# Expert layer of an audio tower: routing weights read back from DRAM and multiplied in PSUM in place of a selecting matmul, with the up projection three pairs ahead

## The chip, the cores and the metric

The kernel runs on one core of a Trainium2 chip. The metric is the device time of one execution, in microseconds (us); the kernel before takes 3534.96 us, the median of 3 runs (3534.22 to 3535.00). A core has five engines that work side by side, each through its own instructions in order: TensorE (PE, matrix products into PSUM), VectorE (DVE), ScalarE (ACT), GpSimd (POOL) and SyncE (SP, which here issues the DMAs). They wait for one another through semaphores.

## The reference, cut to what matters

The whole is five layers over 4096 tokens of 128 channels: a convolutional stem, a bidirectional state-space mixer, an expert-choice layer, an attention layer, and the expert layer that the change is about. Only the last is touched. For each token it is

```
scores = xf @ w_gate.T                                # 64 experts
top_vals, top_idx = top_k(scores, 6)
comb = zeros(T, 64); comb[t, top_idx] = softmax(top_vals)
x1 = silu(einsum('td,eid->tei', xf, w1))              # 64 inner channels an expert
x3 = einsum('td,eid->tei', xf, w3)
y  = einsum('tei,eid->ted', x1 * x3, w2)
routed = einsum('ted,te->td', y, comb)
shared = silu(xf @ w_sg.T) * (xf @ w_su.T) @ w_sd.T   # 256 inner channels
out = routed + shared                                 # added to the residual
```

The kernel computes every expert for every token and multiplies the inner activations by `comb`, which is zero but for six experts a token.

## The kernel before, in words

`experts_stage` handles the tokens in 8 tiles of 512 (`TILES`, `TOK`). The inner channels of the 64 experts and of the shared part stand side by side: 34 chunks (`CH`) of 128 channels a tile, of which the first 32 (`PAIRS`) hold two experts each and the last two are shared. A number in float32 precision is split into a high part and a remainder, both in a fast format of TensorE, so that every product is three matmuls: high by high, low by high, high by low. For each chunk c the work is:

- PE, `up`: three matmuls into `P1` (L2359 to L2361, gate half), three into `P3` (L2368 to L2370, up half), and for the 32 pairs one more into `PW` (L2376). That one multiplies `pick`, a table of ones that selects two rows, by `parts`, the routing weights split in two; it spreads the two experts' weights over 64 partitions each.
- ACT, `silu` (L2442): silu of `P1` into `s1`.
- DVE, `product` (L2557) and `weigh` (L2565): `hx` = `s1` times `P3`, then `hf` = `hx` times `PW`.
- ACT, `hidden_high` (L2449): the high part `hh` of `hf`. POOL, `hidden_low` (L2310): the remainder `hl`.
- PE, `down`: three matmuls that add to `PO` (L2386 to L2388), the sum of the tile.

All of these buffers are double. PE's order is written out: `up(c + 2)`, then `down(c)`. ACT's is `silu(c + 1)`, then `hidden_high(c)`. Each engine waits in that order, so a late chunk holds back all that stands behind it.

Beside that, each tile prepares the next one's routing: `gate_scores` on PE after c = 8, `gate_top` on DVE after c = 10, `gate_mask` after c = 12, `gate_exp` on ACT after c = 14 (with a load of a function table before and another at the next silu), `gate_weights` on DVE after c = 16, `gate_turn` on PE after c = 18, `gate_copy` on ACT after c = 19 and `gate_split` on DVE after c = 21. At a tile's end ACT copies `PO` (`copy_sum`, L2454), as the first thing of the next tile's turn; PE transposes the copy (`turn`) and DVE adds it to the residual (`final`).

In the first tile the weights arrive as well, in 8 pieces of three arrays. DVE casts each array's piece to its high part (L2542) and subtracts that for the remainder (L2544): pieces 0 and 1 before the first chunk, and pieces 2 to 7 after the chunks c = 1, 5, 9, 13, 17 and 21 (`split_piece`).

`drive` runs tiles 0 and 1 as written-out code, tiles 2 to 5 as two passes of a loop over two tiles, and tiles 6 and 7 written out again.

Of the kernel before, what the change touches and what calls it, by code (L numbers as in the profile page):

```python
# [14 lines left out]
P = 128  # L15
# [2191 lines left out]
def experts_stage(nc, a, R, XT, ident, out):  # L2207
# [8 lines left out]
    PIECE = CH * P // PIECES  # L2216
    FULL, GONE = 3.0e38, -3.0e38
    with ExitStack() as ctx:
# [8 lines left out]
        eye2 = m.sb("eye2", [P, E])  # L2227
        raw = [m.sb(f"x_raw{i}", [P, PIECE]) for i in range(3)]
        pick = m.sb("x_pick", [P, E, INTER], F32R)
# [12 lines left out]
        parts = [m.sb(f"x_parts{i}", [P, TOK], F32R) for i in range(2)]  # L2242
        s1 = [m.sb(f"x_s1{i}", [P, TOK]) for i in range(2)]
        hx = [m.sb(f"x_hx{i}", [P, TOK]) for i in range(2)]
        hf = [m.sb(f"x_hf{i}", [P, TOK]) for i in range(2)]
        hh = [m.sb(f"x_hh{i}", [P, TOK], F32R) for i in range(2)]
        hl = [m.sb(f"x_hl{i}", [P, TOK], F32R) for i in range(2)]
        ro = m.sb("x_ro", [P, TOK])
        P1 = [m.ps(f"xP1{i}", [P, TOK]) for i in range(2)]
        P3 = [m.ps(f"xP3{i}", [P, TOK]) for i in range(2)]  # L2250
        PW = [m.ps(f"xPW{i}", [P, TOK]) for i in range(2)]
# [3 lines left out]
        names = ("gate_loaded up1_loaded up3_loaded down_loaded hidden_high hidden_split consts pick_ready x_copied x_high x_split w_high w_split scores_done gate_chain top_ready "  # L2255
                 "mask_ready exp_done comb_ready comb_turned comb_copied parts_ready gate_half_done up_half_done up_done silu_done product_done "
# [21 lines left out]
        def _(sp):  # L2278
            sp.dma_start(wg[:, :], a["x_wg"]).then_inc(s["gate_loaded"], 16)
            sp.dma_start(eye2[:, :], a["eye2"]).then_inc(s["gate_loaded"], 16)  # L2280
            for k in range(PIECES):
# [6 lines left out]
            with sp.Fori(0, TILES) as T:  # L2288
                sp.wait_ge(s["final_ready"], T + 1)
                sp.dma_start(out[:, bass.ds(T * SUB, SUB), :], R[:, bass.ds(T * SUB, SUB), :]).then_inc(s["stored"], 16)  # L2290
            sp.wait_ge(s["stored"], 16 * TILES)

        @block.gpsimd
        def _(pool):
# [12 lines left out]
            def hidden_low(T, c):  # L2307
                g = CH * T + c
                pool.wait_ge(s["hidden_high"], g + 1)
                nc.gpsimd.tensor_tensor(hl[c % 2][:, :], hf[c % 2][:, :], hh[c % 2][:, :], ALU.subtract  # L2310
                                        ).then_inc(s["hidden_split"], 1)
# [5 lines left out]
            def unit(T, i, has_next, has_prev):  # L2317
                for c in range(CH):
                    hidden_low(T, c)
# [8 lines left out]
        def _(pe):  # L2328
            pe.wait_ge(s["gate_loaded"], 32)
# [16 lines left out]
            def up(T, i, c):  # L2346
# [3 lines left out]
                last = c - 2 if c >= 2 else CH - 2 + c  # L2350
                cols = slice(c * P, (c + 1) * P)
                if isinstance(T, int) and T == 0:
                    pe.wait_ge(s["w_split"], 3 * (((c + 1) * P - 1) // PIECE + 1))
                if c == 0:
                    pe.wait_ge(s["x_split"], T + 1)
                    pe.wait_ge(s["parts_ready"], T + 1)
# [11 lines left out]
                nc.tensor.matmul(P3[c % 2][:, :], w3h[:, cols], xh[i][:, :], start=True, stop=False)  # L2368
                nc.tensor.matmul(P3[c % 2][:, :], w3l[:, cols], xh[i][:, :], start=False, stop=False)  # L2369
                mm = nc.tensor.matmul(P3[c % 2][:, :], w3h[:, cols], xl[i][:, :], start=False, stop=True)  # L2370
# [331 lines left out]
```

## Time and profile before

| | |
|---|---|
| median of 3 runs | 3534.96 us |
| the profiled execution | 3567.69 us |
| its span | 3565.9 us |
| mean granted TensorE clock | 0.952 |
| PE busy over the span | 3093.5 us (87%) |
| DVE, ACT, POOL busy | 2419.8, 1795.1, 1809.1 us (68%, 50%, 51%) |

The profile records one execution. Its times are from the start of the span. The expert stage is its last fifth: PE's first matmul of a chunk starts at 2849.8 us, and PE's last one of a chunk at 3560.0. A share of busy time is an average over five different layers, so only rows of this stage say what the change meets. A matmul's record is longer than its turn: matmuls overlap, and what one costs is the distance from its start to the next one's start. The clock column is the share of full speed that TensorE was granted: 1.00 is 2.4 GHz and 0.50 is 1.2 GHz.

### The profile page before, as it was taken

How to read it: one execution, taken by the hardware profiler on the slowest of the kernel's cores; microseconds unless marked ns; L12 is line 12 of the kernel's file. 1: busy time of each engine (PE TensorE's matmuls, PEld its weight loads, DVE VectorE, ACT ScalarE, POOL GpSimd, SP SyncE). 2: the span in 40 equal slices, each digit the busy share in tenths (PEclk: the TensorE clock that was granted, in tenths of full speed). 3: DMA queues.
4: the chain of work that ended last, by engine and by line, in shares of the span. 5: the costliest groups of instructions: out<-in, count | busy, mean ns of one | idle time of the engine just before them, and what ended most of it. 6: DMA issues, size and time to landing. Idle time of an engine off the chain costs nothing. (4 is left out here: it accounts for less than half of the span.)

```text
span 3565.9 us, 42895 instructions
## 1 busy us (share of the span) xinstructions
PE 3093.5 (87%) x11767; PEld 1842.2 (52%) x11767; DVE 2419.8 (68%) x4127; ACT 1795.1 (50%) x3135; POOL 1809.1 (51%) x1418
## 2 busy tenths in 40 slices
PE   8788888368988888888769999799999779999999
PEld 3344444223333333333346666477777557777777
DVE  1488888649999999999923422456566476666665
ACT  0255555166665665656425544355555434544454
POOL 0488888247777777776730100123223235555555
PEclk9999999679999999999979999899999889999999
DMA  1000000011111111111111321333433220000000
GB/s 30 0 5 9 5 9 0 24 53 71 60 72 60 71 59 71 60 62 69 60 49 38 82 48 24 99 119 130 141 108 128 68 57 4 4 4 4 4 4 7
DMA packets 69514, 175.51 MB, mean 49 GB/s; under 512 B 5673, under 2 KB 43434, under 8 KB 56706
## 3 DMA queue, kind: packets, MB, share of 16 engines
q1 hardware_dynamic: 69378, 173.84, 14.9%
q8 instruction: 68, 1.11, 0.1%
q14 instruction: 68, 0.56, 0.1%
HBM read 137.51 MB, written 36.31 MB: 49 GB/s over the span
## 5 line engine op out<-in xcount | busy, mean ns | idle before, releaser
L774 POOL TENSOR_TENSOR hc<-hs,Cs 128x1024 f32<-128x1024 f32 x256 | 603.2, 2360 | 235.7 <-DVE hs L1190 228.1
L1190 DVE TENSOR_TENSOR_SCAN hs<-dA,dbx 128x1024 f32<-128x1024 f32 x256 | 584.2, 2282 | 19.3 <-DVE dbx L1184 2.9
L2310 POOL TENSOR_TENSOR x_hl<-x_hf,x_hh 128x512 fp32r<-128x512 f32 x272 | 351.7, 1293 | 357.5 <-ACT x_hh L2449 356.9
L1087 ACT ACTIVATE dA<-dl,negA 128x510 f32<-128x510 f32 x512 | 340.7, 714 | 374.8 <-DVE hs L1190 315.8
L895 PE MATMUL PY<-hc,ident 128*128 128x512 f32 x1024 | 510.2, 622 | 13.6 <-POOL hc L774 13.5
L2557 DVE TENSOR_TENSOR x_hx<-x_s,xP 128x512 f32<-128x512 f32 x256 | 175.7, 686 | 219.9 <-PE xP L2370 168.5
L1184 DVE TENSOR_TENSOR dbx<-du,dbx 128x1024 f32<-128x1024 f32 x256 | 309.0, 1207 | 12.0 <-PE dbx L887 7.0
L2442 ACT ACTIVATE x_s<-xP 128x512 f32<-128x512 f32 x272 | 162.7, 598 | 292.6 <-PE xP L2361 291.9
L895 PEld LDWEIGHTS PY<-hc,ident 128*128 128x128 f32 x1024 | 200.4, 197 | 192.2 <-issue 139.4
L887 PE MATMUL dbx<-rows,pick 96*128 96x512 bf16 x512 | 160.8, 397 | 138.1 <-DVE hs L1190 137.7
L1837 POOL TENSOR_TENSOR th2s<-th,ri 128x256 f32<-128x256 f32 x128 | 79.2, 618 | 387.0 <-DVE ri L2138 385.1
L1554 ACT ACTIVATE hb<-ePH,e_b 128x512 f32<-128x512 f32 x256 | 175.3, 689 | 180.2 <-PE ePH L1444 179.8
L1455 PE MATMUL ePO<-hb,e_w 128*128 128x512 f32 x512 | 237.4, 592 | 0.0
L2037 ACT ACTIVATE ex<-aPS,nm 128x256 f32<-128x256 f32 x256 | 119.3, 471 | 188.3 <-DVE nm L2132 188.3
L887 PEld LDWEIGHTS dbx<-rows,pick 96*128 96x128 bf16 x512 | 38.7, 100 | 316.2 <-DVE hs L1190 232.6
L2449 ACT ACTIVATE x_hh<-x_hf 128x512 fp32r<-128x512 f32 x272 | 170.1, 625 | 50.8 <-DVE x_hf L2565 49.1
L265 PE MATMUL PO<-g,w 128*128 128x512 f32 x384 | 185.9, 622 | 3.1 <-ACT g L367 2.6
L2565 DVE TENSOR_TENSOR x_hf<-x_hx,xPW 128x512 f32<-128x512 f32 x256 | 176.1, 688 | 12.1 <-POOL x_hl L2310 2.4
L256 PE MATMUL PH<-y,w 128*128 128x512 f32 x384 | 178.3, 601 | 0.9 <-ACT y L349 0.9
L367 ACT ACTIVATE g<-PH,b 128x512 f32<-128x512 f32 x192 | 118.1, 686 | 113.6 <-PE PH L256 113.6
L2143 DVE TENSOR_TENSOR al<-aPA,ah 128x512 fp32r<-128x512 f32 x128 | 87.8, 686 | 110.9 <-ACT ah L2043 110.7
L483 DVE SCALAR_TENSOR_TENSOR cv<-HP,dww,cv 128x512 f32<-128x512 f32 x192 | 154.7, 806 | 9.2 <-DVE cv L483 2.1
(307 smaller groups left out, 7138.3 us busy)
## 6 DMA issues: line engine op xcount, KB each, us to landing
Cs<-state_outputs SPq DMA_DIRECT2D x64, 1024.0 KB, 4.7
head_dots<-dots SPq DMA_DIRECT2D x32, 1024.0 KB, 4.4
by_head<-head_dots SPq DMA_DIRECT2D x32, 1024.0 KB, 4.8
wb<-token_weights SPq DMA_DIRECT2D x8, 2048.0 KB, 13.8
x_raw<-in_x_w SPq DMA_DIRECT2D x24, 272.0 KB, 2.9
w<-in_tok_w SPq DMA_DIRECT2D x16, 192.0 KB, 2.5
wb<-in_e_w SPq DMA_DIRECT2D x1, 2048.0 KB, 8.0
e_w<-in_e_w SPq DMA_DIRECT2D x1, 2048.0 KB, 12.4
```

Of the source, the lines that this page charges most:

```text
L256: mm = nc.tensor.matmul(PH[:, f, :], w1[wi][:, f * P:(f + 1) * P], y[t % 2][:, :], start=True, stop=True)
L265: mm = nc.tensor.matmul(PO[:, :], w2[wi][:, f, :], g[t % 2][:, f, :], start=(f == 0), stop=(f == FC - 1))
L774: nc.gpsimd.tensor_tensor(hc[n % NHC][:, :, :], hs[n % NHS][:, :, :], Cs[k % 2][:, n % CG:n % CG + 1, :].to_broadcast([P, CH, TOK]), ALU.m ...
L887: mm = nc.tensor.matmul(dbx[n % 2][:, c, :], pick[:, n, :], rows[d][:, :], start=True, stop=True)
L895: mm = nc.tensor.matmul(PY[c][:, :], ident[:, :], hc[n % NHC][:, c, :], start=(n == 0), stop=(n == S - 1))
L1087: ins = nc.scalar.activation(dst[:, :, lo:lo + L - 1], src[:, :, lo:lo + L - 1], ACT.Exp, scale=negA[:, d, c, n:n + 1])
L1184: nc.vector.tensor_tensor(x, du[d][:, :, :], x, ALU.mult).then_inc(s["dbx_ready"], 1)
L1190: nc.vector.tensor_tensor_scan(order(d, hs[n % NHS][:, :, :]), order(d, dA[d][n % NDA][:, :, :]), order(d, dbx[n % 2][:, :, :]), 0.0, ALU. ...
L1455: mm = nc.tensor.matmul(PO[i][:, :], w2[:, e, f, :], hb[i][:, f, :], start=(f == 0), stop=(f == FC - 1))
L2310: nc.gpsimd.tensor_tensor(hl[c % 2][:, :], hf[c % 2][:, :], hh[c % 2][:, :], ALU.subtract).then_inc(s["hidden_split"], 1)
L2557: nc.vector.tensor_tensor(dst[c % 2][:, :], s1[c % 2][:, :], P3[c % 2][:, :], ALU.mult).then_inc(s["product_done" if c < PAIRS else "hidde ...
L2565: nc.vector.tensor_tensor(hf[c % 2][:, :], hx[c % 2][:, :], PW[c % 2][:, :], ALU.mult).then_inc(s["hidden_ready"], 1)
```

## The change

1. The matmul into `PW` is gone, with `pick`, `parts`, the DMA of `eye2` and `gate_split`. In its place SP stores `cf`, the 64 rows of routing weights of a tile, in a DRAM buffer (`store_comb`) and reads them back spread over partitions (`load_share`): for each group of four pairs two DMAs, one for each expert of the pairs, fill one of two buffers `share` of 128 partitions x 4 x 512.
2. `weigh` now comes before `product`: it multiplies `P3` by `share` in place in PSUM, and `product` multiplies that by `s1` into `hf`.
3. The banks that `PW` leaves make `P3` four buffers; `hh` and `hl` have four as well. PE's order is `up(c + 3)`, then `down(c)`.
4. `copy_sum` moves from ahead of chunk 0's work to after it.
5. In the first tile ACT makes the high parts of the weights (`weights_high`), and DVE only the remainders. SP's loads of the weights alternate with its loads of `share`.

The diff, cut to its core:

```
@@ SP
+            def store_comb(T, i):
+                sp.wait_ge(s["comb_copied"], T + 1)
+                apart(sp)
+                sp.dma_start(comb_dram[i, :, :], cf[:, :]).then_inc(s["comb_stored"], 16)
+            def load_share(T, i, k):
+                if k == 0:
+                    sp.wait_ge(s["comb_stored"], 16 * (T + 1))
+                    apart(sp)
+                after(sp, "up_weighed", PAIRS * T + PER * (k - 1))
+                apart(sp)
+                for half in range(2):
+                    src = comb_dram[i, 2 * PER * k + half:2 * PER * (k + 1):2, :].partition_broadcast(INTER)
+                    sp.dma_start(share[k % 2][half * INTER:(half + 1) * INTER, :, :], src
+                                 ).then_inc(s[f"share_loaded{k % 2}"], 16)
...
+            def unit(T, i, has_next, has_prev):
+                for k in range(GROUPS):
+                    if k >= 2:
+                        load_share(T, i, k)
+                    if isinstance(T, int) and T == 0 and k + 2 < PIECES:
+                        weights(k + 2)
+                    if has_prev and k == 2:
+                        store_out(T - 1)
+                    if has_next and k == 6:
+                        store_comb(T + 1, 1 - i)
+                if has_next:
+                    load_share(T + 1, 1 - i, 0)
+                    load_share(T + 1, 1 - i, 1)
+            weights(0)
+            weights(1)
+            store_comb(0, 0)
+            load_share(0, 0, 0)
+            load_share(0, 0, 1)
@@ TensorE, up and down
-                if last >= PAIRS:
-                    after(pe, "hidden_ready", g - 1)
-                else:
-                    after(pe, "product_done", (T if c >= 2 else T - 1) * PAIRS + last + 1)
+                after(pe, "hidden_ready", g - 3)
...
-                if c < PAIRS:
-                    mm.then_inc(s["up_half_done"], 1)
-                    pk = pick[:, 2 * c:2 * c + 2, :].rearrange("p e i -> p (e i)")
-                    after(pe, "hidden_ready", g - 1)
-                    apart(pe)
-                    mm = nc.tensor.matmul(PW[c % 2][:, :], pk, parts[i][:, :], start=True, stop=True)
...
-                    if c + 2 < CH:
-                        up(T, i, c + 2)
+                    if c + AHEAD < CH:
+                        up(T, i, c + AHEAD)
@@ ScalarE
+            def weights_high(k):
+                piece = slice(k * PIECE, (k + 1) * PIECE)
+                for n, (name, wh) in enumerate((("up1_loaded", w1h), ("up3_loaded", w3h), ("down_loaded", w2h))):
+                    act.wait_ge(s[name], 16 * (k + 1))
+                    nc.scalar.activation(wh[:, piece], raw[n][:, :], ACT.Copy).then_inc(s["w_high"], 1)
...
-                if has_prev:
-                    copy_sum(T - 1)
                 for c in range(CH):
+                    if has_prev and c == 1:
+                        copy_sum(T - 1)
...
+                    if isinstance(T, int) and T == 0 and c % 4 == 1 and c // 4 + 2 < PIECES:
+                        weights_high(c // 4 + 2)
@@ VectorE
+            def weigh(T, i, c):
+                third = P3[(2 * i + c) % 4]
+                if c % PER == 0:
+                    k = c // PER
+                    dve.wait_ge(s[f"share_loaded{k % 2}"], 32 * (GROUPS // 2 * T + k // 2 + 1))
+                    apart(dve)
+                dve.wait_ge(s["up_done"], CH * T + c + 1)
+                nc.vector.tensor_tensor(third[:, :], third[:, :], share[c // PER % 2][:, c % PER, :], ALU.mult
+                                        ).then_inc(s["up_weighed"], 1)
...
-                nc.vector.tensor_tensor(hf[c % 2][:, :], hx[c % 2][:, :], PW[c % 2][:, :], ALU.mult
+                nc.vector.tensor_tensor(hf[c % 2][:, :], s1[c % 2][:, :], P3[(2 * i + c) % 4][:, :], ALU.mult
                                         ).then_inc(s["hidden_ready"], 1)
...
                 for c in range(CH):
-                    product(T, c)
                     if c < PAIRS:
-                        weigh(T, c)
+                        weigh(T, i, c)
+                    product(T, i, c)
...
-                    if has_next and c == 21:
-                        gate_split(T + 1, 1 - i)
```

On PE, one turn in the first tile before, from a chunk's first up matmul to the end of the down product of the chunk two back (`xP` stands for `P1` and `P3`, `xPW` for the spread weights, `xPO` for the sum):

```order
 L2359 MATMUL xP<-x_xh,x_w1h 128x512
 L2360 MATMUL xP<-x_xh,x_w1l 128x512
 L2361 MATMUL xP<-x_xl,x_w1h 128x512
 L2368 MATMUL xP<-x_xh,x_w3h 128x512
 L2369 MATMUL xP<-x_xh,x_w3l 128x512
 L2370 MATMUL xP<-x_xl,x_w3h 128x512
 L2376 MATMUL xPW<-x_parts,x_pick 128x512
 L2386 MATMUL xPO<-x_hh,x_w2h 128x512
 L2387 MATMUL xPO<-x_hh,x_w2l 128x512
 L2388 MATMUL xPO<-x_hl,x_w2h 128x512
```

The same turn now; its down product is that of the chunk three back:

```order
 L2396 MATMUL xP<-x_xh,x_w1h 128x512
 L2397 MATMUL xP<-x_xh,x_w1l 128x512
 L2398 MATMUL xP<-x_xl,x_w1h 128x512
 L2402 MATMUL xP<-x_xh,x_w3h 128x512
 L2403 MATMUL xP<-x_xh,x_w3l 128x512
 L2404 MATMUL xP<-x_xl,x_w3h 128x512
 L2414 MATMUL xPO<-x_hh,x_w2h 128x512
 L2415 MATMUL xPO<-x_hh,x_w2l 128x512
 L2416 MATMUL xPO<-x_hl,x_w2h 128x512
```

Ten matmuls have become nine. On ACT, before, around the copy of the first tile's sum (`x_ro`; `x_s` is silu, `x_hh` the high part):

```order
 L2442 ACTIVATE x_s<-xP 128x512
 L2449 ACTIVATE x_hh<-x_hf 128x512
 L2454 ACTIVATE x_ro<-xPO 128x512
 L2442 ACTIVATE x_s<-xP 128x512
 L2449 ACTIVATE x_hh<-x_hf 128x512
```

The same place now:

```order
 L2473 ACTIVATE x_s<-xP 128x512
 L2480 ACTIVATE x_hh<-x_hf 128x512
 L2473 ACTIVATE x_s<-xP 128x512
 L2480 ACTIVATE x_hh<-x_hf 128x512
 L2485 ACTIVATE x_ro<-xPO 128x512
```

The copy has moved behind one silu and one high part of the new tile. On DVE, before, around a piece of weights in the first tile (`x_raw` is the loaded piece):

```order
 L2557 TENSOR_TENSOR x_hx<-x_s,xP 128x512
 L2565 TENSOR_TENSOR x_hf<-x_hx,xPW 128x512
 L2542 CAST x_w1h<-x_raw 128x544
 L2544 TENSOR_TENSOR x_w1l<-x_raw,x_w1h 128x544
 L2542 CAST x_w3h<-x_raw 128x544
 L2544 TENSOR_TENSOR x_w3l<-x_raw,x_w3h 128x544
 L2542 CAST x_w2h<-x_raw 128x544
 L2544 TENSOR_TENSOR x_w2l<-x_raw,x_w2h 128x544
```

The same place now:

```order
 L2577 TENSOR_TENSOR xP<-xP,x_share 128x512
 L2589 TENSOR_TENSOR x_hf<-x_s,xP 128x512
 L2567 TENSOR_TENSOR x_w1l<-x_raw,x_w1h 128x544
 L2567 TENSOR_TENSOR x_w3l<-x_raw,x_w3h 128x544
 L2567 TENSOR_TENSOR x_w2l<-x_raw,x_w2h 128x544
```

The three casts have left DVE; they stand on ACT, behind the high part of the same chunk, and each remainder waits for its cast there.

## Rows read from the trace of the kernel before

**Rows 1.** Busy us by engine in stretches: first tile, seventh, eighth; PEclk, DMA, GB/s.
```profile
2850.00:2965.00 115.00, 96.59 (x363) 73.04 (x364) 82.95 (x142) 43.87 (x76) 46.79 (x36) 0.89 0.18 49
3395.00:3481.00 86.00, 81.76 (x358) 65.24 (x357) 53.85 (x99) 43.01 (x76) 45.64 (x36) 1.00 0.01 4
3481.00:3566.00 85.00, 77.03 (x333) 61.10 (x331) 45.29 (x66) 38.61 (x69) 43.85 (x34) 0.99 0.02 7
```

**Rows 2.** Timeline of one steady chunk: start us, us, instruction, idle time before it.
```profile
3201.23 0.39 PE L2359 MATMUL xP<-x_xh,x_w1h 128*128 128x512 f32 x1
3202.12 0.60 ACT L2442 ACTIVATE x_s<-xP 128x512 f32<-128x512 f32 x1 [1.19 <-PE xP L2361]
3202.39 0.40 PE L2370 MATMUL xP<-x_xl,x_w3h 128*128 128x512 f32 x1
3203.55 0.40 PE L2359 MATMUL xP<-x_xh,x_w1h 128*128 128x512 f32 x1
3203.63 0.69 DVE L2565 TENSOR_TENSOR x_hf<-x_hx,xPW 128x512 f32<-128x512 f32 x1
3204.94 0.62 ACT L2449 ACTIVATE x_hh<-x_hf 128x512 fp32r<-128x512 f32 x1
3205.64 1.30 POOL L2310 TENSOR_TENSOR x_hl<-x_hf,x_hh 128x512 fp32r<-128x512 f32 x1 [1.04 <-ACT x_hh L2449]
```

**Rows 3.** Waits of PE over the stage: us in total, times, longest.
```profile
PE xPO L2386 <- POOL x_hl L2310: 39.6, 36, 1.6
PE xP L2359 <- issue: 2.7, 1, 2.7
```

**Rows 4.** Timeline of PE in the second tile: its four stalls.
```profile
2968.61 0.47 PE L2386 MATMUL xPO<-x_hh,x_w2h 128*128 128x512 f32 x1 [1.51 <-POOL x_hl L2310]
3000.98 0.47 PE L2386 MATMUL xPO<-x_hh,x_w2h 128*128 128x512 f32 x1 [0.69 <-POOL x_hl L2310]
3007.09 0.47 PE L2386 MATMUL xPO<-x_hh,x_w2h 128*128 128x512 f32 x1 [1.21 <-POOL x_hl L2310]
3012.82 0.47 PE L2386 MATMUL xPO<-x_hh,x_w2h 128*128 128x512 f32 x1 [0.85 <-POOL x_hl L2310]
```

**Rows 5.** Instructions that read `pick`: count, ns min/median/max, first and last start us.
```profile
L2376 PE MATMUL xPW<-x_parts,x_pick x256: 387/394/632, 2852.5 to 3551.6; 128*128 128x512 f32 x128
```

**Rows 6.** Timeline of DVE and ACT, second tile: blocks of routing work and what follows.
```profile
2994.49 0.48 DVE L2497 TENSOR_SCALAR x_nmx<-x_top 128x4 f32<-128x4 f32 x1
2997.32 0.68 DVE L2557 TENSOR_TENSOR x_hx<-x_s,xP 128x512 f32<-128x512 f32 x1
3000.81 1.28 ACT L2430 ACT_TABLE_LOAD   x1
3004.48 0.60 ACT L2442 ACTIVATE x_s<-xP 128x512 f32<-128x512 f32 x1
3006.51 0.51 DVE L2512 SCALAR_TENSOR_TENSOR x_mask<-x_ex,x_mask 128x64 f32<-128x64 f32 x1
3009.16 0.68 DVE L2557 TENSOR_TENSOR x_hx<-x_s,xP 128x512 f32<-128x512 f32 x1
```

**Rows 7.** Timeline of DVE, first tile: start of a weight piece, first instruction after it.
```profile
2869.76 0.75 DVE L2542 CAST x_w1h<-x_raw 128x544 fp32r<-128x544 f32 x1
2870.54 0.73 DVE L2544 TENSOR_TENSOR x_w1l<-x_raw,x_w1h 128x544 fp32r<-128x544 f32 x1
...
2874.38 0.42 DVE L2534 CAST x_xh<-x_xb 128x512 fp32r<-128x512 f32 x1
```

**Rows 8.** A slow stretch of the first tile: length, PE busy, PEclk, DMA, GB/s.
```profile
2877.70:2884.40 6.70, 6.04 (x14) 0.50 0.00 0
```

**Rows 9.** DMA issues: out<-in, count, KB each, median us to landing.
```profile
Cs<-state_outputs SPq DMA_DIRECT2D x64, 1024.0 KB, 4.7
wb<-token_weights SPq DMA_DIRECT2D x8, 2048.0 KB, 13.8
```

**Rows 10.** An operation of the mixer layer on PSUM in place: ns min/median/max.
```profile
L1184 DVE TENSOR_TENSOR dbx<-du,dbx x256: 1194/1206/1230, 759.4 to 1784.7; 128x1024 f32<-128x1024 f32 x128
```

More of the change, by code:

```diff
@@ L2226, in experts_stage @@
         w2l = m.sb("x_w2l", [P, CH * P], F32R)
-        eye2 = m.sb("eye2", [P, E])
         raw = [m.sb(f"x_raw{i}", [P, PIECE]) for i in range(3)]
-        pick = m.sb("x_pick", [P, E, INTER], F32R)
+        share = [m.sb(f"x_share{i}", [P, PER, TOK]) for i in range(2)]
         xb = [m.sb(f"x_xb{i}", [P, TOK]) for i in range(2)]
@@ L2279, in _, with weights @@
             sp.dma_start(wg[:, :], a["x_wg"]).then_inc(s["gate_loaded"], 16)
-            sp.dma_start(eye2[:, :], a["eye2"]).then_inc(s["gate_loaded"], 16)
-            for k in range(PIECES):
+            def weights(k):
                 for n in range(3):
@@ L2286, in _, with store_out @@
                                  ).then_inc(s[("up1_loaded", "up3_loaded", "down_loaded")[n]], 16)
-            with sp.Fori(0, TILES) as T:
+            def store_comb(T, i):
[12 more added lines that the diff above has]
+                                 ).then_inc(s[f"share_loaded{k % 2}"], 16)
+            def store_out(T):
                 sp.wait_ge(s["final_ready"], T + 1)
+                apart(sp)
                 sp.dma_start(out[:, bass.ds(T * SUB, SUB), :], R[:, bass.ds(T * SUB, SUB), :]).then_inc(s["stored"], 16)
+            def unit(T, i, has_next, has_prev):
[16 more added lines that the diff above has]
+            load_share(0, 0, 1)
+            drive(sp, lambda: None, unit, lambda: store_out(TILES - 1))
             sp.wait_ge(s["stored"], 16 * TILES)
@@ L2399, in prologue @@
                 gate_turn(0)
-                pe.wait_ge(s["pick_ready"], 1)
-                up(0, 0, 0)
-                up(0, 0, 1)
+                for c in range(AHEAD):
+                    up(0, 0, c)
             def unit(T, i, has_next, has_prev):
                 for c in range(CH):
-                    if c + 2 < CH:
-                        up(T, i, c + 2)
+                    if c + AHEAD < CH:
+                        up(T, i, c + AHEAD)
                     elif has_next:
-                        up(T + 1, 1 - i, c + 2 - CH)
-                    down(T, c)
+                        up(T + 1, 1 - i, c + AHEAD - CH)
+                    down(T, i, c)
                     if has_prev and c == 1:
@@ L2434, in gate_copy @@
                 act.wait_ge(s["comb_turned"], T + 1)
-                after(act, "parts_ready", T)
+                after(act, "comb_stored", 16 * T)
+                apart(act)
                 nc.scalar.activation(cf[:, :], PX[0:E, :], ACT.Copy).then_inc(s["comb_copied"], 1)
+            def weights_high(k):
[3 more added lines that the diff above has]
+                    nc.scalar.activation(wh[:, piece], raw[n][:, :], ACT.Copy).then_inc(s["w_high"], 1)
             def silu(T, c):
```

97 lines of the change are left out of this document (38 added, 59 removed).

## The prediction

> **What bounds the kernel now.** I read the windows by tile first. A tile in the middle of the expert stage lasts 86 us, and PE is busy for 81.7 of them at the full clock, DVE for 53.9, ACT for 43.0, POOL for 45.6 [rows 1]. PE is the bound, and DMA is idle (share 0.01). The first tile is different: 115 us, clock 0.89, DVE busy for 83 us. There DVE and PE hold each other up.
>
> The timeline of a steady chunk gives the unit of the whole argument. The first matmul of one chunk starts at 3201.23 and that of the next at 3203.55: 2.32 us for ten matmuls, 0.232 us each [rows 2]. Nothing else is in that distance, so a matmul less is worth 0.232 us, as long as what stands behind PE follows.
>
> Whether it follows is read from the slack of that chunk. Call U the start of its first matmul. The last matmul into `P3` starts at U+1.16, the silu at U+0.89, the high part on ACT at U+3.71, the remainder on POOL at U+4.41, done at U+5.71 [rows 2]. Its down product comes after two more turns and seven matmuls: U + 2x2.32 + 7x0.232 = U+6.26. Slack: 0.55 us. Anything on DVE, ACT or POOL that takes more than that at once stalls PE.
>
> The waits of PE say the same: 39.6 us in 36 waits, all for the remainder on POOL [rows 3]. A steady tile has four, 1.51, 0.69, 1.21 and 0.85, in all 4.3 us [rows 4]. The first is the tile's change (ACT copies the finished sum before the new tile's first high part); the other three follow `gate_mask`, `gate_exp` and `gate_weights`.
>
> **The matmul that goes.** 256 of them [rows 5], 0.232 us each: 59.4 us. (In the stretches of the first tile at half clock one is dearer, 1 us in all, left out.)
>
> **The new slack.** A turn is now 9 x 0.232 = 2.09 us. `P3` is complete at U+1.16+0.40 = U+1.56, DVE starts 0.1 later, and its two operations of 0.69 [rows 2] end at U+3.1. ACT has the next chunk's silu in front of the high part: it starts at U+2.09+0.89 = 2.98, and the high part 0.50 behind it as now (3204.94 against 3202.12+2.32), so at U+3.48. The remainder starts 0.70 later and is done at U+5.48. The down product comes after three turns and six matmuls: U + 6.27 + 1.39 = U+7.66. Slack: 2.2 us, against 0.55. Silu has to be done when the chunk two on starts, U+4.18, and could be at U+1.49: slack 2.7. Per chunk DVE needs 1.38, ACT 1.22 and POOL 1.30 of 2.09 us, so PE stays the bound.
>
> `weigh` now writes PSUM, which no row of this stage does. The mixer has the operation on PSUM in place, 1206 ns for 1024 columns [rows 10], 603 for 512; the row for `hf` has 690. I take 0.69. Either end leaves DVE below PE, so it costs nothing.
>
> **Tile changes.** With the copy after chunk 0's high part, the first remainder no longer waits for the old sum. The old sum's last matmul ends at about U(2)+2.2, the copy takes 0.60 as a silu does [rows 2], and the second high part behind it and a silu is 1.9 late on its slack of 2.2. So the 1.51 goes, at 6 changes: 9 us. The seventh, ahead of the fifth tile, is under a wait of 2.7 us for "issue" [rows 3], at the loop's second pass; that stays. If a late copy costs 0.3 instead, 7 us.
>
> **The routing work.** It stays, but PE now gives it less cover a chunk: DVE regains 2.09-1.38 = 0.71 us instead of 0.94. `gate_mask` holds DVE for 2.83 us, `gate_exp` holds ACT for 3.67, `gate_weights` holds DVE for 2.65 [rows 6]. `gate_top` stands two chunks ahead of the mask, and the scores now reach it later, since PE's `down(8)` is one turn further behind; DVE arrives at the mask about 1.1 late. Then the mask: 1.1 + 2.83 - 0.71 = 3.2 late, less the slack of 2.2 gives 1.0 of stall. At that stall the slack is used up. Two chunks later 0.8 of lateness is left, `gate_exp` adds 3.67, ACT regains 2.09-1.22 = 0.87: 3.6 late, stall 1.4 to 1.8. `gate_weights`: 1.0 + 2.65 - 0.71, stall 0.8. In all 3.5 us a tile where there is 2.75 now: six tiles, 4.5 us lost. Bounds: all stalls go (a gain of 16) or they double (a loss of 16).
>
> **The first tile.** A piece of weights blocks DVE for 4.62 us [rows 7]; PE stalls by that less the slack, about 4.1. In the new order DVE waits for the first cast on ACT (about 0.7, by the 0.62 for a 512-column copy [rows 2]) and subtracts three times; without the casts 3 x 0.73 plus up to 1 where POOL works beside it: 3.9 to 4.3. Stall 4.3 - 2.2 = 2.1. Six pieces, 2.0 us each: 12 us. Fewer stalls also mean less half clock: 0.89 over 115 us is 25 us at half, 12 us lost [rows 1, 8], but I count only 2 of it, because 2.1 us of stall may trip it as well. Against that, the new start. Before the first `weigh`, SP stores the routing weights and reads them back, two DMAs in a row, the second 4.7 us by the row of `Cs` [rows 9], behind the loads of piece 1, while ACT casts; up to now no DMA stood there. PE has one more chunk to do meanwhile. I charge 6 us. Together +8 us; bounds -5 (the trip bare, and ACT held by late pieces) and +20.
>
> The Trainium skill (TensorE: Matmul & The Clock Gate, "Part 1: The HAM clock gate") says that TensorE's clock is set to full or half by how busy it has recently been. The trace agrees in the first tile: after stalls the stretch of 6.7 us is at 0.50 [rows 8], and the routing stalls of today's steady tiles trip nothing. By that rule, stalls packed closer than today's would cost clock in every tile, which is the second rival below.
>
> **DMA.** A group of `share` is 1 MB. `Cs` is the same shape of transfer, rows of DRAM spread over partitions, 1024 KB in 4.7 us [rows 9]. A buffer is free after the last `weigh` of the group before the last, five turns less 0.7 ahead of its next use: 9.7 us. Hidden, 5 us to spare. The worst row for such a spread is 2048 KB in 13.8, or 6.9 a MB, hidden too. Cost nothing. SP's stores of `out` and of the next weights stand between loads, with waits that are over by then.
>
> **Last tile.** No routing, 85 us in its window with drain [rows 1]. Its gain is its 32 matmuls, counted.
>
> **Sum.** 59.4 + 9 - 4.5 + 8 = 72 us. The profiled execution, 3567.7, would be 3496. It is 33 us (0.9%) above the median of the runs; scaled, the gain is 71, and the time 3464 us.
>
> **The rivals.**
> 1. *The routing work and the first tile eat half of it.* For it: DVE and ACT lose cover, and DVE waits for ACT's casts in the first tile. Against: slack quadruples. Stalls double (-16 instead of -4.5) and the first tile gains nothing: 72 - 11.5 - 8 = 52; 3483 us.
> 2. *The clock.* The stall after `gate_exp` and the next lie about 2 us apart, where today's are 6. If they trip a half-clock stretch like the one of 6.7 us [rows 8], or half as long, each costs half its length, 1.7 to 3.4 us, in 7 tiles: 12 to 24. 3476 to 3488 us.
> 3. *Nearly all stalls go*, because the lateness of DVE and ACT never adds up to 2.2: 59.4 + 9 + 14 + 16 = 98; 3437 us.
> 4. *Slower: the spread of the weights becomes the bound.* Two buffers, each loaded (L) and used up (four `weigh` and `product`, 5.5 us): a group takes (L + 5.5)/2. It decides from L = 9.7, where stalls start; a group of four chunks takes 86/8.5 = 10.1 us now, so slower from about L = 15. For it: 64 partitions with 2 KB rows are not the row of `Cs` (8 KB at once). Against: 5 us to spare by that row. With L = 18, 11.75 us a group, 64 groups: 752 us instead of about 700; less what remains of the gain elsewhere, 3575 us.
> 5. *It does not do what it says:* PE's waits take all of the 59 back, within 0.2%, 3535. It needs DVE or ACT to be the bound, and both are at 66% of a turn or less.
>
> **How the numbers follow.** Forecast (3450 to 3476) 0.50; rival 1, 0.18; rival 2, 0.14; rival 3, 0.10; rival 4, 0.05; rival 5, 0.03. The range takes in the first three and most of the fourth: 3442 to 3490 us. Faster by over 0.2% (7 us, about what runs of this kernel can tell apart) is forecast and rivals 1 to 3 and a little of 5: 0.93; within 0.2%: 0.02; slower: 0.05.
>
> **What would show it.** Right: a steady turn of 2.09 us in the timeline, PE's window still over 92% busy; no wait of the first down product at a tile's change; waits after `gate_mask`, `gate_exp`, `gate_weights` of 3 to 4 us a tile; the first tile at 95 to 103 us with a clock above 0.9; DVE waiting for no load of `share` but the first; `weigh` near 0.69. Wrong: a wait of DVE for `share` in each group (rival 4), half-clock stretches in steady tiles (rival 2), a `weigh` of over 1.0 us, which makes DVE the bound, or a first tile of over 110 us.

## The result

The changed kernel took 3494.53 us, median of four runs (3491.49 to 3500.66), beside 3534.98 of before (3534.22 to 3564.8, four runs): a ratio of 0.9878, 95% interval 0.9841 to 0.9916. It is faster by 40 us. Forecast were 3464 us and 3442 to 3490: too low by 30, and 4.5 outside the range.

The profiled executions tell another story. The sum was made against the one of before, 3567.7 us, and gave 3496; that of after took 3495.4. To read both numbers one has to know that executions of either kernel are mostly short or long, some 30 us apart, with a few between: by their times, the three runs of before that the forecast stood on were short, and its profiled execution and all four runs of after were long. Where that comes from is the first finding below.

The windows of after, with the columns of [rows 1]: first tile, seventh, eighth.

```profile
2847.00:2956.60 109.60, 88.02 (x336) 67.49 (x337) 72.29 (x123) 57.37 (x100) 47.16 (x37) 0.89 0.61 152
3391.50:3468.30 76.80, 76.80 (x336) 62.51 (x335) 50.53 (x74) 41.85 (x75) 48.26 (x38) 1.00 0.52 123
3410.20:3486.90 76.70, 75.94 (x330) 61.29 (x329) 47.54 (x69) 41.45 (x74) 48.01 (x38) 1.00 0.42 100
```

PE is busy in all of the seventh tile, and DMA moves 123 GB/s where it moved 4. From last `down` to last `down`, a steady tile went from 85.4 to 76.8 us and the last from 79.3 to 68.2. The first (start of the stage to its last `down`) went from 115.3 to 109.4, starting 2.6 earlier. The span fell by 72.5 us: 2.6 before the stage, 70.0 in it (716.2 to 646.2, from the first `up` matmul to the end).

Timeline of after where the second tile changes into the third (start us, us, instruction, idle time before it):

```profile
3033.38 0.40 PE L2416 MATMUL xPO<-x_hl,x_w2h 128*128 128x512 f32 x1
3033.62 0.39 PE L2396 MATMUL xP<-x_xh,x_w1h 128*128 128x512 f32 x1
3033.90 0.60 ACT L2485 ACTIVATE x_ro<-xPO 128x512 f32<-128x512 f32 x1 [2.46 <-PE xPO L2416]
3034.78 0.39 PE L2404 MATMUL xP<-x_xl,x_w3h 128*128 128x512 f32 x1
3035.01 0.39 PE L2414 MATMUL xPO<-x_hh,x_w2h 128*128 128x512 f32 x1
3035.70 0.41 PE L2396 MATMUL xP<-x_xh,x_w1h 128*128 128x512 f32 x1
3035.84 0.69 DVE L2577 TENSOR_TENSOR xP<-xP,x_share 128x512 f32<-128x512 f32 x1
```

The tenth matmul is gone, and the turn from one L2396 to the next is 2.08 us (2.09 forecast). The old tile's last `down` is the first row; ACT, which has made the new tile's first high part already, copies the sum, and the new tile's first `down` at 3035.01 waits for nothing. `weigh` stands in PSUM.

PE's waits in the stage (us in total, times, longest), against [rows 3], and the three stalls of a steady tile, against [rows 4]:

```profile
PE xPO L2414 <- POOL x_hl L2348: 30.7, 23, 4.3
PE xP L2396 <- ACT x_s L2473: 7.3, 6, 1.2
PE xP L2396 <- issue: 4.0, 2, 2.2
PE xP L2396 <- DVE x_w2l L2567: 3.4, 1, 3.4
```

```profile
2990.93 0.47 PE L2396 MATMUL xP<-x_xh,x_w1h 128*128 128x512 f32 x1 [1.22 <-ACT x_s L2473]
2992.82 0.47 PE L2414 MATMUL xPO<-x_hh,x_w2h 128*128 128x512 f32 x1 [0.26 <-POOL x_hl L2348]
2998.86 0.47 PE L2414 MATMUL xPO<-x_hh,x_w2h 128*128 128x512 f32 x1 [1.66 <-POOL x_hl L2348]
```

The stall at the tile's change has gone, and the one after `gate_mask`; `gate_exp` costs 1.22 + 0.26, and `gate_weights` 1.66. The larger part of the stall for `gate_exp` now stands in front of an `up` matmul, which waits for silu; before it stood in front of `down`. In all it is 3.1 us a tile, from 4.3.

### The profile page after: what moved, and what is told of

Same layout as the page of the kernel before. It is cut to its first block and busy times, and to the rows that moved or that the text cites. A ratio compares the mean times of both kernels' runs of the same rounds, so it can differ in the third digit from the quotient of the medians.

```text
span 3493.4 us, 42432 instructions
## 1 busy us (share of the span) xinstructions
PE 3026.7 (87%) x11511; PEld 1790.5 (51%) x11511; DVE 2398.7 (69%) x4087; ACT 1803.4 (52%) x3158; POOL 1807.3 (52%) x1418
## 5 line engine op out<-in xcount | busy, mean ns | idle before, releaser
L1837 POOL TENSOR_TENSOR th2s<-th,ri 128x256 f32<-128x256 f32 x128 | 78.9, 617 | 384.8 <-DVE ri L2138 382.4
L2577 DVE TENSOR_TENSOR xP<-xP,x_share 128x512 f32<-128x512 f32 x256 | 178.0, 695 | 92.4 <-PE xP L2404 80.9
L2589 DVE TENSOR_TENSOR x_hf<-x_s,xP 128x512 f32<-128x512 f32 x272 | 187.0, 688 | 77.9 <-ACT x_s L2473 42.0
L2037 ACT ACTIVATE ex<-aPS,nm 128x256 f32<-128x256 f32 x256 | 119.0, 469 | 187.9 <-DVE nm L2132 187.9
```

What stands on the lines that cost most here:

```text
L2577: nc.vector.tensor_tensor(third[:, :], third[:, :], share[c // PER % 2][:, c % PER, :], ALU.mult).then_inc(s["up_weighed"], 1)
L2589: nc.vector.tensor_tensor(hf[c % 2][:, :], s1[c % 2][:, :], P3[(2 * i + c) % 4][:, :], ALU.mult).then_inc(s["hidden_ready"], 1)
```

## Experiments

Stage lengths here run from the first `up` matmul to the end of the span: 716.2 in before, 646.2 in after. In all traces whose stage is that of before they are 713.3 to 717.8, and with the stage of after 643.8 to 646.2, so a difference of 2 to 4 us between single traces proves little. A ratio is to the runs of before made beside the kernel in question, with its 95% interval.

**Both again**, unchanged, to see how executions spread.

> The kernel before, unchanged. The change is worth 72.5 us between the two traces (spans 3565.9 and 3493.4 us) but only 40.5 us between the medians of the runs (3534.98 and 3494.53). Theory A: the profiled execution of before was one of its long ones, 30 us above the usual 3535, and what was longer in it lies outside what the change touches or in the layers ahead; then a trace near 3535 shows the same four stalls a tile (4.3 us) and a steady turn of 2.32 us in the expert stage, and the 30 us less elsewhere. Theory B: the 30 us lie in the expert stage itself: then a trace near 3535 has its first matmul of a chunk near 2849.8 us again and a stage of about 683 instead of 713 us, with turns shorter than 2.32 us or without the stalls. Either way the median is 3535 within 3 us. If the trace comes out near 3566 again, the profiler's own weight on this kernel is the third theory.

> The changed kernel, unchanged. Its four executions so far spread from 3491.5 to 3500.7 us, where three of before stand within 0.8 us. Theory A (an execution is long or short by what happens outside the stage): the spread comes back, 3490 to 3501, median 3494 within 4 us, and its traces differ ahead of 2832 us. Theory B (the stage): two traces of it differ inside the expert stage, above all in the first tile, where loads and casts meet.

Before: ten runs from 3529.8 to 3566.9, median 3544.1. After: 3454.4, 3461.8, 3469.3, 3489.5, ratio 0.9809 (0.9749 to 0.9869). Both spread over more than 35 us, on one chip. The profiled execution of after was 3454.4 this time, 41 us less than the first, yet its stage was 644.7, only 1.5 less, and the time from the first matmul into `PH` to the stage 2688.7 (2696.2 in the first), 7.5 less, which stays unexplained. The other 32.0 us lie in the opening: that matmul came at 119.0 us and not at 151.0. The convolution of the stem (instruction, duration ns min/median/max, first and last start us), in before, after and after again:

```profile
L228 PE MATMUL PC<-xin,ew x112: 1061/1061/1223, 12.1 to 121.6; 80*128 80x512 f32 x112
```

```profile
L228 PE MATMUL PC<-xin,ew x112: 1057/1061/1219, 12.2 to 121.7; 80*128 80x512 f32 x112
```

```profile
L228 PE MATMUL PC<-xin,ew x112: 590/593/1220, 12.4 to 91.0; 80*128 80x512 f32 x112
```

The work is the same. Up to 55 us the two executions of after are alike; then fourteen of these matmuls take 12.15 us in the one and 6.41 in the other, half clock against full:

```profile
55.22 12.15 PE L228 MATMUL PC<-xin,ew 80*128 80x512 f32 x14
```

```profile
55.39 6.41 PE L228 MATMUL PC<-xin,ew 80*128 80x512 f32 x14
```

From 55 to 98 us PE was busy for 43.00 of 43 us in the first execution of after and stayed at half. (The clock column says 1.00 here; the durations say otherwise.)

```profile
55.00:98.00 43.00, 43.00 (x71) 19.43 (x70) 8.54 (x40) 4.60 (x7) 3.62 (x6) 1.00 0.00 1
```

In the twelve traces with this opening the clock rises at 55 to 56 us (six), 70, 98, 112 or 156 to 157 us (three), and the first `PH` matmul comes at 119, 126, 139, 145 or 151: this draw is the larger part of the spread.

**The selecting matmul alone taken out of before.** The later chunks are multiplied by what the first two left in PSUM, so the weights are not the reference's.

```diff
-                if c < PAIRS:
-                    mm.then_inc(s["up_half_done"], 1)
+                if c < PAIRS and not (isinstance(T, int) and T == 0 and c < 2):
+                    pass
+                elif c < PAIRS:
...
-                if c < PAIRS:
-                    dve.wait_ge(s["up_half_done"], PAIRS * T + c + 1)
-                else:
-                    dve.wait_ge(s["up_done"], g + 1)
+                dve.wait_ge(s["up_done"], g + 1)
```

> The kernel before with one edit: the selecting matmul is left out but for the first two chunks, so that all later chunks are multiplied by what those left in PSUM. DVE, ACT, POOL and the stalls of the order stay. It measures the matmuls that go, alone. If a turn is bound by PE all through, 254 x 0.232 = 59 us less than before in the runs (3476 us), less what the stalls grow (with two chunks of lead the slack of 0.55 us shrinks with the shorter turn, to about 0: up to 2 us more a tile, so 3476 to 3492). If the usual execution of before is bound by something else than its trace shows (theory B above), it gains much less, 20 to 30 us: 3505 to 3515.

Stage 689.1, a steady tile 81.5 us; ratio 0.9957 (0.9917 to 0.9997), with six of its ten runs long. Only 24 to 29 us of the 59 arrive, by the stages of before. PE's largest waits:

```profile
PE xPO L2387 <- POOL x_hl L2310: 53.5, 36, 1.9
PE xP L2368 <- DVE x_hx L2555: 7.4, 7, 1.8
```

The first was 39.6 [rows 3]. In the third tile the quiet turns (those without routing work or a stall) alternate between 2.09 and 2.22 us, where 2.09 was due. With a lead of two the slack is too small for faster turns.

**The lead alone back to two pairs**, all else as in after.

```diff
-    AHEAD = 3
+    AHEAD = 2
```

> The changed kernel with one edit: the up projection two chunks ahead instead of three. Read from the trace, expert stage only (646 us in the change's trace, 716 before). By my sum the slack with a turn of 2.09 us and two ahead is 7.66-2.09 = 5.57 less 5.48, about 0.1 us: the matmuls are saved but the stalls of a steady tile grow from 3.2 to about 9, so 7 tiles cost 40 us: stage near 685, close to the kernel without the selecting matmul alone (689). If instead the lead is worth little and order and DMA do the work, the stage stays within 10 us of 646.

One run, 3499.05 us; stage 678.6, a steady tile 79.8. The third pair is worth 32 to 35 us: 3.0 in each steady tile, about 8 in the first, 5 in the tile with the loop's second pass and 4.5 in the last. A steady tile shows both ways in which it pays:

```profile
3047.80 0.47 PE L2414 MATMUL xPO<-x_hh,x_w2h 128*128 128x512 f32 x1 [1.27 <-POOL x_hl L2348]
3053.92 0.47 PE L2414 MATMUL xPO<-x_hh,x_w2h 128*128 128x512 f32 x1 [1.69 <-POOL x_hl L2348]
3059.96 0.47 PE L2414 MATMUL xPO<-x_hh,x_w2h 128*128 128x512 f32 x1 [1.60 <-POOL x_hl L2348]
```

Stalls are 4.6 us for 3.1 (not 9, as expected), and the quiet turns alternate between 2.10 and 2.21 us where after has 2.08 and 2.11: the other 1.5 us of the tile's 3.0.

**The copy of the sum early again.**

```diff
-                    if has_prev and c == 1:
+                    if has_prev and c == 0:
                         copy_sum(T - 1)
```

> The changed kernel with one edit: the copy of the finished sum back at the head of the new tile's work on ACT. By my sum the high part of chunk 0 then waits for the last down product: the old sum ends at U(2)+2.2, copy, silu, high part and remainder take 3.3, so down(0), due at U(3)+1.39, is 1.9 us late: seven tile changes, 13 us, stage near 659. The rival: with a slack of 2.2 us the place of the copy no longer matters, and the stage stays at 646.

One run, 3473.41 us; stage 657.7, a steady tile 78.9. Two stalls come at each tile's change, 1.35 for silu and 0.24 for the remainder:

```profile
3002.89 0.47 PE L2396 MATMUL xP<-x_xh,x_w1h 128*128 128x512 f32 x1 [1.35 <-ACT x_s L2473]
3004.78 0.47 PE L2414 MATMUL xPO<-x_hh,x_w2h 128*128 128x512 f32 x1 [0.24 <-POOL x_hl L2348]
```

So the later copy is worth 12 to 14 us, near the 13 expected.

**The share loaded only once**: from the third group on, weights of the wrong experts are applied.

```diff
-                    if k >= 2:
-                        load_share(T, i, k)
...
-                if has_next:
-                    load_share(T + 1, 1 - i, 0)
-                    load_share(T + 1, 1 - i, 1)
...
-                if c % PER == 0:
+                if c % PER == 0 and c // PER < 2 and isinstance(T, int) and T == 0:
```

> The changed kernel with one edit: the routing weights are spread to the two buffers only once, in the first tile; the later 62 groups reuse them, so the weights are wrong and 62 MB of DMA are gone; the stores stay. If the transfers are hidden and disturb nobody, the time stays at 3494 within 3 us. If they cost something that my sum left out (DVE, ACT or PE slowed at SBUF, or DVE waiting in each group), it falls by up to 30 us, to 3465, which would be the time that I forecast.

Stage 645.0, as in after; the ratio is 0.9803 (0.9736 to 0.9869), near that of after_again. The 62 MB of reloads (124 loads of 512 KB) are hidden. In after, the DMA row (out<-in, count, KB, median us to landing) and DVE's waits for it (us, times, longest):

```profile
x_share<-expert_shares SPq DMA_DIRECT2D x128, 512.0 KB, 6.5
```

```profile
DVE xP L2577 <- DMA x_share<-expert_shares: 6.4, 1, 6.4
```

The one wait is the first. The two halves of a group are issued together, so with the median of 6.5 a group has landed in some 7 us against the 9.7 that it has (the slowest single load took 10.1).

**The casts of the weights back on DVE.**

```diff
-                    if isinstance(T, int) and T == 0 and c % 4 == 1 and c // 4 + 2 < PIECES:
-                        weights_high(c // 4 + 2)
...
+                    dve.wait_ge(s[name], 16 * (k + 1))
+                    nc.vector.tensor_copy(wh[:, piece], raw[n][:, :]).then_inc(s["w_high"], 1)
                     dve.wait_ge(s["w_high"], 3 * k + n + 1)
```

> The changed kernel with one edit: the high parts of the weights are cast on DVE again, each just ahead of its remainder; the order of the loads is the new one. It asks what the casts on ACT bring in the first tile (from the first matmul of a chunk to the last down product of the tile: 109.4 us in the change's trace, 115.3 before; forecast for it were about 100). My sum had 4.62 us of DVE block with its own casts and 4.3 with ACT's; in the change's trace the block is 4.0 to 4.5 and DVE sits idle 1.3 in it for the first cast. If the place of the casts is worth as little as that, the first tile gets at most 3 us longer (112). If the casts on ACT hold silu back as much as they free DVE, it gets shorter, 105 to 109.

One run, 3464.93 us; stage 649.8, first tile 113.2 against 109.4. So the casts on ACT bring some 4 us, by one trace (this tile took 108.3 to 109.4 in three traces of after); the prediction's blocks, 4.62 and 4.3 us a piece, made that 2. The half clock lasted 31 us of this tile and 23 in after, and half of that difference is 4 us, so the clock alone can account for the gain.

**The routing weights ahead of the second piece of weights on SP.**

```diff
             weights(0)
-            weights(1)
             store_comb(0, 0)
             load_share(0, 0, 0)
+            weights(1)
             load_share(0, 0, 1)
```

> The changed kernel with one edit: in the first tile SP stores the routing weights and loads the first group of share before it loads piece 1 of the weights. In the change's trace DVE's first weigh waits 6.4 us for share and PE's first down product stands 4.3 us; the store was issued at 2847.5 and landed 3.9 us later behind piece 1. If that trip is what the first tile lost against my sum, share lands some 3 us sooner and the stage gets 3 us shorter (643). The rival: SP issues the store behind a wait for piece 0 anyway, and piece 1 comes later by as much, which holds ACT's casts, the first silu and PE: no gain or 2 us longer.

One run, 3487.46 us; stage 646.6, nothing gained. DVE no longer waits for the share, but ACT now waits 11.17 us for the raw weights, in front of silu, and PE with it:

```profile
2848.83 0.66 ACT L2467 ACTIVATE x_w1h<-x_raw 128x544 fp32r<-128x544 f32 x1 [11.17 <-DMA x_raw<-in_x_w]
2855.15 0.77 PE L2396 MATMUL xP<-x_xh,x_w1h 128*128 128x512 f32 x1 [11.48 <-issue]
```

In after the same stretch has stalls of 2.19 (silu behind ACT's casts and a table load) and 4.33 (the share). With both on one queue, the one that is loaded first saves its own wait and lengthens that of the other.

**The routing steps spread out**, so that one block's lateness is gone before the next.

```diff
-                    if has_next and c == 8:
+                    if has_next and c == 6:
                         gate_scores(T + 1, 1 - i)
-                    if has_next and c == 18:
+                    if has_next and c == 22:
                         gate_turn(T + 1)
...
-                    if has_next and c == 14:
+                    if has_next and c == 16:
                         gate_exp(T + 1)
...
-                    if has_next and c == 16:
+                    if has_next and c == 20:
                         gate_weights(T + 1)
```

(`gate_copy` goes from 19 to 23, the store of the weights from group 6 to 7.)

> The changed kernel with the routing work of the next tile set further apart: scores after c = 6 instead of 8, exp after 16 instead of 14, weights after 20 instead of 16, turn after 22, copy after 23, store in the eighth group. The steady tile of the change has three stalls, 1.22 and 0.26 after exp and 1.65 after weights, 3.1 us. My account of them: exp makes ACT 3.67 us late, weights DVE 2.65 (3.6 where GpSimd works beside it), each on a slack of 2.2, and the second meets what the first left. Apart, weights costs nothing to 0.7 and exp 0.6 to 1.2: 1.5 to 2.5 us less a tile, 6 tiles and a part of the first: stage 630 to 637 us instead of 645. If the stalls do not add up but each comes from its own block alone, the stage stays at 643 to 646.

Stage 637.1, a steady tile 74.2 us; four runs within 3448.45 to 3450.66, ratio 0.9726 (0.9663 to 0.979). The ratio flatters it, since all four were short and half of the runs of before beside them long; the stage is the measure. The stalls of a steady tile are 0.26 and 0.36 us:

```profile
3034.54 0.47 PE L2414 MATMUL xPO<-x_hh,x_w2h 128*128 128x512 f32 x1 [0.26 <-POOL x_hl L2348]
3043.52 0.47 PE L2414 MATMUL xPO<-x_hh,x_w2h 128*128 128x512 f32 x1 [0.36 <-POOL x_hl L2348]
```

Five middle tiles gain 2.6 each. The sixth, at whose start the loop's second pass stalls for 2.63 + 1.98 on "issue", takes 81.8 us where it took 78.4.

**The opening warmed up**: twelve matmuls of 128 rows before the convolution, in both kernels.

```diff
+            pe.wait_ge(s_hot, 1)
+            for _ in range(12):
+                nc.tensor.matmul(PC[:, :], g[0][:, 0, 0:P], g[0][:, 0, :], start=True, stop=True)
             pe.wait_ge(s_x, 64)
```

> The kernel before with one edit far from the change: while PE waits for the first input (to 12 us), it runs twelve 128x512 matmuls on a tile of ones; their result is overwritten. In the traces so far the stem's convolution starts alike to 55 us in all executions, and then TensorE goes to the full clock at 55.4, 98 or 157 us, which makes the span up to 33 us shorter or longer, in both kernels. Theory C: that opening, and not the change, is what made the change look worth 40 us in the medians and 72 in the traces. If a busy PE ahead of the first input settles the clock, every execution is near the short ones: 3505 to 3530 us, with a spread of a few us. If the clock goes by chance whatever PE did, the spread of 3528 to 3570 comes back.

> The changed kernel with the same twelve matmuls at its opening. Against the run beside it (the kernel before with them) the opening is alike if theory C holds, and the change is worth what the traces say: 72 us, 3433 to 3458 us here. If the change is really worth 40, this is 40 below the other one.

Before: ten runs of 3525.6 to 3562.8, median 3529.1, ratio 0.9967 (0.9932 to 1.0002). After: 3453.0 to 3458.6, median 3457.1, ratio 0.9745 (0.9684 to 0.9805); between the two medians lie 72.0 us. The warm-up brings full clock at 5 to 7 us, but it does not last. The window from 22.6 us, behind a wait of 2.12 us, has PE busy throughout at 0.50, and so has the next:

```profile
22.60:30.00 7.40, 7.40 (x11) 3.17 (x10) 1.27 (x8) 0.00 (x0) 1.22 (x2) 0.50 0.00 0
30.00:90.00 60.00, 59.22 (x90) 25.41 (x89) 10.20 (x48) 5.10 (x7) 4.84 (x8) 0.50 0.00 0
```

In warm_before the clock came back at 152 us, in warm_after at 51. A warm-up does not hold the draw off: two of the ten runs of before are still long. Whether it makes them rarer, too few runs say.

**All 128 rows in the convolution**: `xin` and its weights padded with rows of zeros from row 80, the same sums.

```diff
-        xin = m.sb("xin", [CIN, B, LP])
+        xin = m.sb("xin", [P, B, LP])
...
-        ew = m.sb("ew", [CIN, TAPS, P])
+        ew = m.sb("ew", [P, TAPS, P])
...
+            nc.vector.memset(xin[64:P, :, :], 0.0).then_inc(s_hot, 1)
+            nc.vector.memset(ew[64:P, :, :], 0.0).then_inc(s_hot, 1)
```

> The kernel before with one edit in the stem, far from the change: the first convolution's matmuls contract over all 128 rows, of which the last 48 hold zeros (two memsets on DVE ahead of the first loads, 4 to 7 us), instead of over 80. In all traces TensorE is at half clock through the first 43 us of that convolution although it is busy for 38 of them, and goes to full at 55, 70, 98, 112 or 157 us; on 128-row matmuls put ahead of it, it went to full within 5 us. Theory D: the 80-row contraction leaves the clock undecided, and that draw sets an execution long or short. Then with 128 rows the clock is full early in every execution, the first PH matmul starts near 100 us instead of 119 to 151, and the runs lie within 5 us of one another near 3510. If the number of rows has nothing to do with it, the runs spread over 30 us again, 4 to 7 us later than before's.

> The changed kernel with the same edit of the stem. Under theory D its opening is that of the run beside it, so the medians are to differ by what the stages differ in the traces, 70 us: near 3440. If the change is worth 40 us in the runs for a reason of its own, they differ by 40.

> The version that the runs point to: the changed kernel, the routing work set further apart (8 us less in the stage, 637 us) and 128 rows in the stem. Under theory D: 3432 us, within 5 us in all runs. Without it: 3455 to 3490.

> The changed kernel once more, unchanged, for the spread alone. Its first four executions were all long (3491 to 3501), the four on another chip 3454 to 3490. If the opening is a draw, its executions fall in the same two heaps as before's, 72 us lower: most of them 3453 to 3463, some 3489 to 3500, few between, and the median near 3460.

The long executions are gone: rows_before had ten runs of 3517.5 to 3528.1, median 3523.3 (ratio 0.9956, 0.9926 to 0.9985); rows_after four of 3451.4 to 3454.9, median 3452.6 (0.9765, 0.9725 to 0.9804). Plain after beside them spread from 3458.5 to 3472.0 in six, median 3467.3 (0.9805, 0.9773 to 0.9837), and plain before from 3527.3 to 3570.5 in seventeen. The convolution in rows_after, all at full clock but its first matmuls:

```profile
L230 PE MATMUL PC<-xin,ew x112: 590/592/1222, 17.7 to 80.9; 128*128 128x512 f32 x112
```

The clock was up at 22.4, 22.3 and 23.8 us in these three traces (before, after, spread). Of the seventeen runs of plain before only three were long, so ten runs with none prove little; that the clock was up by 24 us in three traces of three, and in none of twelve before 55, is the evidence. Two things came with the rows, two memsets and a start of the convolution 5 us later. The same wait as in the warmed kernels speaks against them. In rows_after PE waits for 2.12 us behind the first fourteen matmuls, and the clock is at half from 29.1 us:

```profile
28.36 0.66 PE L242 MATMUL PT<-ident,cv 128*128 128x128 f32 x4 [2.12 <-ACT cv L338]
28.86 7.88 PE L230 MATMUL PC<-xin,ew 128*128 128x512 f32 x14
38.00 6.18 PE L230 MATMUL PC<-xin,ew 128*128 128x512 f32 x14
```

With 128 rows it is back at full after 3.4 us. With 80 rows, behind the same wait after a stretch at full clock, it stayed at half for 27 us in warm_after and 130 in warm_before.

With the draw away, the change is worth 3523.3 - 3452.6 = 70.7 us; the stages, 717.8 and 646.0, say 71.8. With the spread routing as well it is 3435.3 (3430.1 to 3441.5), ratio 0.971 (0.967 to 0.975), the fastest of all. (The runs of before with 128 rows were expected near 3510 and came at 3523: their first `PH` matmul is at 108.7 us and not near 100.)

## Why the prediction was wrong, and where it was right

**The step that failed** is the last of the sum: the profiled execution "is 33 us (0.9%) above the median of the runs; scaled, the gain is 71". It took 33 us to be a slowness spread evenly over the program, one that each run of after would lack as well. They sat in the first 151 us, at half clock (a short execution has that stretch done in 119), and they come or don't come to each execution of either kernel. With all four runs of after long, the same sum says 3496, and 3494.5 was measured. The row was in reach: 1061 ns for a matmul of 512 columns, in a kernel whose others mostly take 390 to 620. The range, which moved only the terms of the change, left out a term as large as half the gain. The forecast of 71 us for the change itself holds: 70.7 with 128 rows, 72.0 with the warm-up. That the draw is in the opening and goes with the 80 rows is shown by the traces and the three kernels with 128 rows; why 80 rows leave it open is not, and why after drew long four times in one set of runs and not in the next is open.

**Right by the right reason.** The turn (2.09) and `weigh` in PSUM at 0.69:

```profile
L2577 DVE TENSOR_TENSOR xP<-xP,x_share x256: 680/694/700, 2859.0 to 3479.7; 128x512 f32<-128x512 f32 x128
```

The stall at the tile's change: 9 us forecast, 12 by early_copy. The DMA at nothing, by load_once, though the group takes 7 us and not 4.7. No half clock in steady tiles (rival 2) and no DMA bound (rival 4). Of rival 1, the first tile came true, the doubled stalls did not.

**Mis-sized, with sum near right.** That the sum of the terms (72) and the difference of the two traces (72.5) agree is in part luck, since errors in the tiles cancel.

The matmul was put at 59.4 "as long as what stands behind PE follows". It follows only with the lead of three: alone the matmul brings 24 to 29, and the third pair the other 32 to 35. The prediction read the slacks rightly (0.55 and 2.2), but its sum books both parts under the matmul.

The routing stalls were put at 3.5 us a tile and are 3.1, with errors that cancel in part. The mask was given 1.0 us and costs 0 to 0.13, because its operation took 0.42 us and not 1.39. In before (first pair) it began just behind POOL's remainder and ended 0.15 us after it; in after (second pair) most of the remainder was over:

```profile
2995.97 1.29 POOL L2310 TENSOR_TENSOR x_hl<-x_hf,x_hh 128x512 fp32r<-128x512 f32 x1 [1.01 <-ACT x_hh L2449]
2996.01 1.39 DVE L2505 TENSOR_SCALAR x_mask<-x_mr 128x256 f32<-128x256 f32 x1
2981.62 1.30 POOL L2348 TENSOR_TENSOR x_hl<-x_hf,x_hh 128x512 fp32r<-128x512 f32 x1
2982.65 0.42 DVE L2540 TENSOR_SCALAR x_mask<-x_mr 128x256 f32<-128x256 f32 x1
```

The second stall, at `gate_weights`, was put at 0.8 and is 1.66.

The steady tile gained 8.6 us; the terms said 7.4 + 1.5 - 0.75 = 8.2. Six middle tiles (with the loop's second pass) gained 52.8.

The first tile is the term that was wrong: 7.4 + 8 forecast, 8.5 in all measured (2.6 of earlier start, 5.9 in the tile; the tile of before itself took 111.3 in before_again, so the gain is uncertain by 4). The stall of a piece was put at "about 4.1" before and "4.3 - 2.2 = 2.1" after, 12 us for six. No row had the 4.1. From the first piece on, PE's waits in this tile sum to 16.8 us in before, 2.8 a piece with the routing's among them, and to 14.7 in after, 2.4 a piece: 2 us gained, not 12. The half clock stayed at 23 us (24 before), and the start cost 2.2 + 4.3 of stall, near the 6 charged. What the tile lost, the last one gave: 11 us for its 7.4. With a lead of two it takes 72.7 us and with three 68.2, so 4.5 of the 11 go with the third pair.

## What to carry over

Before a gain is taken off a median, look for where the profiled execution differs from the other runs: compare the duration of one kind of matmul in each stage with its best elsewhere, and give a stage that can run at either clock its own term in the range. Work taken off a bound engine is worth its time only where the chain behind it has slack for the faster turn; count the lead as part of the price. Two blocks on in-order engines that each overdraw the slack cost less when moved apart: moving the routing steps by two to four chunks gave another 7 to 9 us.

## What the runs showed of the hardware

With 80 rows, TensorE stayed at half clock (fourteen matmuls of 512 columns in 12.15 us, 6.2 to 6.4 at full) for the first 43 to 111 us of a convolution in which it was hardly ever idle, and rose at another point in each execution. In the three longest executions it did not rise in the convolution at all, but 6 us into the 128-row matmuls into `PH`, which follow it behind a wait of 13.6 us and shorter ones. With 128 rows, 48 of them zeros, it rose at 22 to 24 us, 5 to 6 us from the first matmul, in each of three traces. Of the 41 us between two executions of after, 32 come from this.

In the first 157 us the granted clock of before and after is given as 1.00, while the matmuls there take 1061 ns: there the duration of a matmul tells the clock, and that column does not. The Trainium skill (TensorE: Matmul & The Clock Gate, "Part 1: The HAM clock gate") says that activity releases the throttle; this trace disagrees in its opening, where PE was busy for 43.00 of 43 us and stayed at 1.2 GHz, and the measurement decides. After a warm-up, a wait of 2.12 us was followed by half clock again, for 27 and 130 us with 80 rows; with 128 rows for 3.4 us.

The same conversion on DVE took 0.44, 0.84 or 1.54 us by where it fell (`x_w2h`, `x_w1h` and `x_w3h` in one piece of dve_casts). POOL's subtraction for a remainder (`x_hl`, once `x_xl`) fits all of it. In the traces of before and dve_casts, each cast of weights and each mask over 0.5 us (12 and 7 of them) began while such a subtraction ran on POOL; a cast ended 0.30 us behind it and a mask 0.15 us, and none that began with POOL idle was long. The six long masks of spaced (0.96 to 1.16 us) do the same. It looks like a wait of DVE for POOL; a kernel with POOL's work moved was not run.
